# ScalarE's order in the delta-rule loop: layernorm rows after the deltas and both masked operands

### Which function is being tuned?

```python
x = x + 0.5 * ffn(layernorm(x))
x = x + attn(layernorm(x))
x = x + 0.5 * ffn(layernorm(x))

# attn, per head, token after token:
S = S * exp(g_t)
pred = k_t @ S
delta = (v_t - pred) * beta_t
S = S + outer(k_t, delta)
o_t = q_t @ S
# then: o = rmsnorm(o) * norm_weight * silu(gate); out = o @ Wo

# ffn, its scores:
scores = sigmoid(layernorm(x) @ gate_w.T)     # the top 2 of 8 pick the experts
```

### What does the change do?

On ScalarE the layernorm rows of chunk c-3 move from ahead of the copy of the deltas to behind it and behind both maskings; the masking of the next step's queries (`set_grown`) moves ahead of the square root (`deviation`). On TensorE `turn_rows` drops the wait for the last deltas' copy at c = 7, where the rows come after that copy in ScalarE's own order.

```diff
             def turn_rows(c):
                 pe.wait_ge(s["l2_xn"], NG * (c + 1))
-                if c + LN2 >= NC - 1:
+                if c + LN2 >= NC:
                     pe.wait_ge(s["dlt_ok"], NG * NC)
...
                 if 2 <= c < NC + 2:
                     high(c - 2)
-                if LN2 <= c < NC + LN2:
-                    rows(c - LN2)
                 if c < NC:
                     deltas(c)
                 if 0 < c < NC:
                     set_decayed(c)
+                if 0 < c < NC - 1:
+                    set_grown(c + 1)
+                if LN2 <= c < NC + LN2:
+                    rows(c - LN2)
                 if 0 < c <= NC:
                     deviation(c - 1)
-                if 0 < c < NC - 1:
-                    set_grown(c + 1)
                 if LN2 <= c < NC + LN2:
                     high_rows(c - LN2)
                     raw_scores(c - LN2)
```

### What does the profiler show before the change?

One profiled execution on the slowest core, in us unless ns is written; L12 is line 12 of the kernel. 1 busy time (PEld: TensorE's weight loads), 2 busy tenths in 40 slices (PEclk: granted clock), 3 DMA queues, 4 the chain that ended last, 5 costly groups with the idle time before them and its releaser, 6 DMA issues.

```text
span 672.6 us, 15447 instructions
## 1 busy us (share of the span) xinstructions
PE 495.0 (74%) x5290; PEld 449.2 (67%) x5290; DVE 475.6 (71%) x1031; ACT 333.4 (50%) x871; POOL 249.5 (37%) x287
## 2 busy tenths in 40 slices
PE   2677799898989599475200079899666699999992
PEld 1267799888878478345200078888565599999992
DVE  4889344456779896899599549999873754446665
ACT  4662255555576887830680044554524245555540
POOL 1548710053046010233499664351035350044044
PEclk9868799999999799797655579999866899999997
DMA  9994577688622000003500225463413154456335
GB/s 226 296 363 130 171 241 216 198 271 245 201 70 80 1 0 1 0 1 54 139 0 0 94 44 132 106 177 113 119 41 115 50 165 128 126 157 192 109 110 165
DMA packets 87486, 84.81 MB, mean 126 GB/s; under 512 B 35333, under 2 KB 79797, under 8 KB 87157
## 3 DMA queue, kind: packets, MB, share of 16 engines
q1 hardware_dynamic: 64480, 53.78, 27.6%
q0 software_dynamic: 6144, 16.79, 7.9%
q10 hardware_dynamic: 16788, 13.27, 6.9%
HBM read 42.35 MB, written 41.45 MB: 125 GB/s over the span
## 4 chain that ended last, share of the span: by engine, by line
PE 46%; DVE 23%; POOL 10%; DMA 9%; issue 7%; ACT 4%; SPq 1%; POOLq 0%; ACTq 0%; DVEq 0%
PE ps L426 11%; PE ps L427 10%; PE ps L428 10%; DMA xin<-sorted_x 4%; PE ps L690 3%; PE ps L727 3%; POOL U L1592 3%; POOL tmpP L1586 3%; POOL sorted_x L1488 3%; PE ps L904 2%; DVE xres L1817 2%; DVE ysum L1876 1%; DMA xres<-_attn_hidden_states_dram 1%; PE ps L958 1%; DVE qkv L2134 1%
## 5 line engine op out<-in xcount | busy, mean ns | idle before, releaser
L1787 DVE TENSOR_TENSOR a<-sil,ps 128x176 f32<-128x176 f32 x124 | 41.4, 335 | 106.5 <-ACT sil L1134 105.4
L1488 POOL DMA_INDIRECT sorted_x<-xn,posi x64 | 67.2, 1050 | 76.0 <-issue 62.1
L1134 ACT ACTIVATE sil<-ps 128x176 f32<-128x176 f32 x124 | 39.3, 317 | 101.5 <-PE ps L428 100.7
L426 PE MATMUL ps<-w2h,al 88*128 (+1 forms) x248 | 82.3, 332 | 1.0 <-DVE al L1800 0.8
L426 PE MATMUL ps<-w13h,xl 128*128 (+1 forms) x216 | 71.9, 333 | 4.3 <-issue 3.7
L427 PE MATMUL ps<-w2l,ah 88*128 (+1 forms) x248 | 71.3, 288 | 0.0
L428 PE MATMUL ps<-w2h,ah 88*128 (+1 forms) x248 | 71.0, 286 | 0.0
L427 PE MATMUL ps<-w13l,xh 128*128 (+1 forms) x216 | 71.0, 329 | 0.0
L428 PE MATMUL ps<-w13h,xh 128*128 (+1 forms) x216 | 71.0, 329 | 0.0
L1501 POOL DMA_INDIRECT yg<-sorted_y,posi x32 | 32.8, 1026 | 94.7 <-DMA sorted_y<-ysb 75.9
L958 PE MATMUL ps<-R,ttp 64*64 64x64 f32 x384 | 14.6, 232 | 69.7 <-DMA ttp<-inv_in 65.3
(11 more groups left out here) (247 smaller groups left out, 1456.5 us busy)
## 6 DMA issues: line engine op xcount, KB each, us to landing
xin<-sorted_x SPq DMA_DIRECT2D x92, 128.0 KB, 2.4
sorted_y<-ysb SPq DMA_DIRECT2D x92, 128.0 KB, 2.0
sorted_x<-zero SPq DMA_DIRECT2D x8, 736.0 KB, 13.8
kept_w13h<-w13h ACTq DMA_DIRECT2D x18, 176.0 KB
kept_w13l<-w13l ACTq DMA_DIRECT2D x18, 176.0 KB
w13h<-kept_w13h SPq DMA_DIRECT2D x18, 176.0 KB, 3.2
w13l<-kept_w13l SPq DMA_DIRECT2D x18, 176.0 KB, 4.1
r<-in_L_ffn_w_dram SPq DMA_DIRECT2D x16, 176.0 KB, 5.2
```

Of the source, the lines that this page charges most:

```text
L426: pe.matmul(dst, ll, rh, start=start, stop=False, **kw)
L1134: act.activation(t["sil"][:, q % 2, :], ps[:, q % 2, 0:HID], ACT.Silu).then_inc(s["silu_ok"], 1)
L1488: pool.indirect_dma_start(sorted_x[g][:, :], bass.IndirectOffsetOnAxis(ap=ffn[f]["posi"][:, g, n * TOP + k:n * TOP + k + 1], axis=0), rows ...
L1787: v.tensor_tensor(t["a"][:, q % 2, :], t["sil"][:, q % 2, :], ps[:, q % 2, HID:UP], ALU.mult).then_inc(s["a_ok"], 1)
```

### How long did it take before?

| what | value |
|---|---|
| median of 3 runs | 674.11 us |
| the profiled execution, its time and its span | 674.65 us, 672.6 us |
| busy share of the span | TensorE 74%, VectorE 71%, ScalarE 50%, GpSimd 37% |
| first `predict` matmul (L929) of steps 4, 5, 6, 7 | 428.84, 442.03, 455.24, 468.08 us |
| idle time of TensorE ahead of step 3's `update` (L972) | 0.96 us, until the copy of the deltas (L1372) |

### What did the forecast say?

ScalarE's order was taken to make TensorE wait in a serial stage: 3 steps at 1.85 us, plus 0.3 and about 1.2 us, about 7 us, taken as 6.5: 674.1 to 680.6 us, range 676.8 to 683.5.

### Faster or slower?

The kernel now needs 0.95% more time.

| | before | after |
|---|---|---|
| median of 17 runs each | 672.36 us | 678.14 us |
| lowest, highest | 667.46, 679.62 | 672.39, 681.68 |
| ratio to before | | 1.0095, 95% interval 1.0067 to 1.0124 |
| span of the profiled execution | 672.6 us | 677.9 us |

On 672.36 us the ratio is +6.4 us (4.5 to 8.3). The prediction's own ratio was 680.6 / 674.1 = 1.0096. The page of the kernel after: span, and busy time (share of the span) by engine.

A forecast was written before the change was run, and what follows sets the result against it.

The forecast's parts named there:

- The deltas' earlier copy is worth nothing on the path in steps 4 to 6: Chunk loop, state update: first deltas copy could start some 0.3 us sooner, but nobody on the path waits for it.
- TensorE waits for the rows about 1.85 us and all of it goes into the step: Chunk loop, turning of the layernorm rows: TensorE waits about 1.85 us, lengthening each of steps 4, 5 and 6.
- VectorE waits about 1.5 us, but TensorE's wait is the longer: Chunk loop, normalization: the later square root delays VectorE's reciprocal about 1.5 us, less than TensorE's 1.85 us.
- 0.3 us in step 3, 1.2 us in step 7: Losses at the chunk loop's ends: 0.3 us in step 3, about 1.2 us in step 7, where queries aren't masked.
- The total of 6.5 us: Whole kernel: loss taken as 6.5 us from a sum of about 7 us, as little is absorbed.
- The way to the other side: Steps 3 to 7: earlier deltas shorten the recurrence by up to 1.09 us each, kernel near 670 us; faster 0.05.

### Why was the prediction right in direction and size, and where its terms were off?

The kernel became 6.4 us slower (4.5 to 8.3, from the ratio 1.0095), and 5.29 us of that are found in steps 3 to 7 of the chunk loop. The main cause is ScalarE's order. With the layernorm rows behind the deltas and both maskings, TensorE finds the rows not ready and idles 1.48 us ahead of `turn_rows` in each of steps 4 to 6. In TensorE's order the output projection, the second half of the queries, the scores and the next step's predictions stand behind `turn_rows`, so the wait lengthens the step, from 13.20 to 14.38 us in steps 4 and 5. With the rows late and the square root left in its place these steps took 14.71 us, against 13.2, 13.2 and 12.84 before and 14.38 after the change. With the rows behind the deltas but ahead of both maskings, and the square root in its place, they took 13.19, 13.21 and 12.85 us. It is the two maskings ahead of the rows that cost.

- **"The deltas' earlier copy is worth nothing on the path in steps 4 to 6": held.** The state update had no idle time before it, and has none after. The kernel with the rows directly behind the deltas has the early deltas without the late rows, and its steps 4 to 6 are within 0.01 us of before. The deltas were hardly earlier anyway: their second copy ended 2.13 us after the start of their matmuls before and after the change.
- **"TensorE waits for the rows about 1.85 us and all of it goes into the step": right in kind, too large. This is the term of the sum that was mis-sized most.** The terms were 3 x 1.85 = 5.55 us; measured were 1.18, 1.18 and 1.55 us, 3.9 us together. Two things were missed. First, from the start of the deltas' matmuls to the turned rows it took 3.64 us before and 5.19 us after, 1.55 us more and not 1.85: ScalarE's pairs were summed by their durations (1.12, 1.11, 1.09 us), but they start 1.03, 1.01 and 0.98 us after one another, as each begins before the last has ended. The Trainium skill, ScalarE: Activation LUTs, What ACT_TABLE_LOAD costs, says that back-to-back activations overlap by about 93 ns; these starts agree, with 0.09 to 0.10 us at each border. Second, in steps 4 and 5 TensorE's weight loads for the scores stood 0.40 and 0.33 us before the change, waiting for VectorE's low part, and this took up some of the delay: from the turned rows to the next `predict` was 4.63 us before and 4.28 us after. Step 6 had no such slack (4.28 us before already), and it lost the full 1.55 us.
- **"VectorE waits about 1.5 us, but TensorE's wait is the longer": held in rank, not in size.** VectorE idled 0.97 us ahead of the reciprocal, which began 1.05 us later after the start of the deltas' matmuls than before; the same sum of durations had overstated it. With the square root late alone the steps were 14.04 to 14.10 us, 0.9 us (1.2 us in step 6) above before. The two waits run side by side, so the step shows the longer and not their sum: VectorE stood only 0.19 us for TensorE's predictions in the changed kernel. Taking away one of the two gave back little or nothing: with the rows in time and the square root late the steps were 0.3 us shorter than after the change (14.09 against 14.38 us), and with the square root in its place and the rows late they were 0.33 us longer (14.71 us), as the square root then stood ahead of the rows.
- **"0.3 us in step 3, 1.2 us in step 7": -0.05 and +1.43 us measured.** In step 3 TensorE's 1.49 us before the rows took the place of 0.96 us that it had waited for the deltas, and VectorE sets that step's length: it was busy 13.87 of 14.32 us before and 13.82 of 14.27 us after. In step 7 TensorE waited 1.87 us for the rows, and no longer the 0.45 us for VectorE's low part that it had waited ahead of the scores.
- **The total of 6.5 us was nearer than its parts, and that is partly luck.** The terms summed to about 7 us and were trimmed to 6.5 us with no row that gave the trim; the steps they stand for give 5.3 us. What makes up the rest of the measured 6.4 us was not forecast: 0.3 us is step 2 (11.36 us before, 11.67 us after), where VectorE is behind because it waited 0.49 us in step 1 for a square root that the masking had put off, and 0.8 us lies inside the interval and isn't explained.
- **The way to the other side, shorter steps through earlier deltas, did not come.** Steps 4 to 7 became 1.18 to 1.55 us longer, and only step 3 was 0.05 us shorter.

ScalarE does its work in the order of the program: the Trainium skill says the same in PSUM — Partial Sum Buffer, Engine vs sequencer instructions, where ScalarE's queue is strict FIFO and matmuls complete in program order. The trace agrees: the rows' inputs were ready (VectorE's offset was done at 445.89 us in step 5 of the kernel after), and they began at 449.79 us, behind both maskings. TensorE's matmuls kept their order too: the projection's input was ready at 446.82 us, and no matmul of it began before the turned rows at 450.92 us.

The wait that the change drops in `turn_rows` wasn't tried by itself. It acts in step 7 alone, where TensorE waited for the rows and not for the deltas, so it can't have cost anything; this is argued from the trace.

### What carries over to other kernels?

Before putting an instruction later in an in-order engine, find for everything that thereby moves which engine takes it, when that engine gets there, and what stands behind it in that engine's order. A copy that ends before its reader arrives is worth nothing when it comes sooner, while a result that is put back by more than its lead turns into a wait: the rows were ready some 2.35 us ahead of TensorE, came 3.85 us later in the step, and left it waiting 1.5 us. When two waits on different engines run in parallel, count the longer, and expect little from curing one. Measure such changes by step lengths in the trace: in the three kernels whose steps 4 to 6 have no new wait they agree to 0.03 us, where whole runs of the kernel before scatter by 12 us.

### What did the runs show that was not expected?

- **The granted clock fell at a gap of 3.5 us and made it dearer.** With the rows late and the square root ahead of the queries' masking, step 3 has TensorE idle for 3.48 us. In the 2.9 us that followed the granted clock was 0.53, near the 1.2 GHz level, and in the next 3.0 us 0.88; most of the projection's matmuls took 0.41 us instead of 0.28 us, and from the turned rows to the next `predict` it took 5.90 us instead of 4.36 us in the changed kernel's step 3. TensorE had no wait in that stretch, so the 1.54 us between them are the slower clock's. It is one trace of one kernel. After the waits of 1.48 us in the changed kernel the clock stayed at 1.00. The Trainium skill, TensorE: Matmul & The Clock Gate, What's actually happening, says that the throttled state is the default and activity releases it; these rows agree.
- **GpSimd's copies and VectorE's multiplies were slower side by side.** GpSimd's four copies of the keys took 3.39 to 3.40 us in steps 4 and 5 before the change, beside VectorE's normalization multiplies of 1.15 and 1.14 us. In step 6, with no such copies, the multiplies took 0.96 us each. After the change the copies fell partly into VectorE's new wait and took 2.13 us, and the multiplies 1.18 and 0.96 us, some 0.15 us less together. The same shows in step 3 of the kernel with the rows directly behind the deltas: the state update ran sooner, the copies behind it took 2.13 us instead of 3.40 us, and the multiplies took 0.96 us each instead of 1.00 and 1.14 us, which is 0.22 us of VectorE's time in a step that VectorE sets, and the step was 0.22 us shorter. That the overlap is the cause is read from these rows; no run changed it alone. The Trainium skill, GPSIMD Engine Reference, Key points, says that GpSimd shares its SBUF interfaces with VectorE and contends with instructions of two SBUF inputs, as these multiplies are; the rows agree.
